# Third and fourth pass of a graph kernel: one-hot blocks compared as 16-bit integers, half a tile per quad

### Which function is being tuned?

```python
def _L2_gnn_ref(feat, weight, bias, src, dst):          # third pass
    ...
    msg = feat[src] * ci[src, None]
    agg = jax.ops.segment_sum(msg, dst, num_segments=N) * cj[:, None]
    h = jnp.where(in_deg[:, None] > 0, agg, feat)
    return jnp.matmul(h, weight) + bias

def _L3_gnn_ref(x, edge_index, edge_weight, W, bias, gamma, beta):   # fourth pass
    h = x @ W
    msgs = h[src] * edge_weight[:, None]
    agg = jax.ops.segment_sum(msgs, dst, num_segments=x.shape[0])
    ...
x = _layernorm(x + _L2_gnn_ref(...), axis=-1)
x = _layernorm(x + _L3_gnn_ref(...), axis=-1)
```

### Which lines change?

The one-hot blocks are compared as 16-bit integers. `away` now has two 16-bit copies in SBUF (in the `msg` buffer that these passes leave free), one less zero and one less 3200; `hundreds` becomes a resident array of 25 rows of 128 16-bit integers, laid over `rank_last` and `src_lo`. A picked tile is fetched in two halves of 25 and 24 blocks, one half a quad, which makes 94 picked tiles a pass where there were 84; each of them is a gather less for GpSimd. The two one-hot inputs now both lie in SBUF and both have 2-byte elements.

```diff
@@ -21,6 +21,7 @@
 F32 = mybir.dt.float32
 BF16 = mybir.dt.bfloat16
 I32 = mybir.dt.int32
+I16 = mybir.dt.int16
 AX_X = mybir.AxisListType.X
 
 
@@ -109,23 +110,20 @@
     assert TAIL > 14
 
     PARTS = 3
-    BLOCKS = 22
-    BEGIN = 5
+    HALF = -(-NT // 2)
+    BEGIN = 6
 
     def last_turn(g):
 
-        return BEGIN + ((g + 1) * NT - 1) // BLOCKS
+        return BEGIN + 2 * g + 1
 
     picked = [last_turn(g) + 2 for g in range(NQ) if last_turn(g) + 2 < TAIL * GQ]
     order_of = {q: g for g, q in enumerate(picked)}
     pieces = [[] for _ in range(NQ)]
-    for q in range(BEGIN, TAIL * GQ):
-        lo, hi = (q - BEGIN) * BLOCKS, min((q - BEGIN + 1) * BLOCKS, len(picked) * NT)
-        while lo < hi:
-            end = min(hi, (lo // NT + 1) * NT)
-            pieces[q].append((lo // NT, lo % NT, end - lo // NT * NT))
-            lo = end
-    assert all(2 * (q - 1) * CT + 2 * CT >= min(NT, (q - BEGIN + 1) * BLOCKS) for q in range(BEGIN, BEGIN + 3))
+    for g in range(len(picked)):
+        pieces[BEGIN + 2 * g].append((g, 0, HALF))
+        pieces[BEGIN + 2 * g + 1].append((g, HALF, NT))
+    assert 2 * BEGIN * CT >= HALF and 2 * (BEGIN + 1) * CT >= NT
 
     def pieces_before(q):
 
@@ -176,8 +174,8 @@
         ones = sb("ones", [P, P])
         x_nodes = sb("x_nodes", [P, NT, F])
         rank_col = sb("rank_col", [P, ET])
-        rank_last = sb("rank_last", [P, ET])
-        src_lo = sb("src_lo", [P, ET])
+        rank_src = sb("rank_src", [P, 2 * ET])
+        rank_last, src_lo = rank_src[:, 0:ET], rank_src[:, ET:2 * ET]
         src_hi = sb("src_hi", [P, ET])
         starts = sb("starts", [1, ET], I32)
         offs = sb("offs", [1, ET], I32)
@@ -259,7 +257,9 @@
         stage = carve(4 * CT * F).rearrange("p (b t f) -> p b t f", b=4, t=CT)
         left = carve(CT * F).rearrange("p (t f) -> p t f", t=CT)
         src_row = carve(2 * P).bitcast(I32).rearrange("p (b e) -> p b e", b=2)
-        hundreds = carve(NT)
+        assert HALF * P <= 4 * ET and 2 * P <= 2 * TQ * AGG
+        hundreds = rank_src[:, 0:HALF * P // 2].bitcast(I16).rearrange("p (t e) -> p t e", t=HALF)
+        away = [msg[:, k].rearrange("p j w -> p (j w)")[:, 0:P].bitcast(I16).rearrange("p (h e) -> p h e", h=2) for k in range(2)]
         found = spare[:, NT * 2 * F:NT * 2 * F + NT * P // 2].bitcast(BF16).rearrange("p (t e) -> p t e", t=NT)
         assert NT * 2 * F + NT * P // 2 <= 2 * NP
 
@@ -300,7 +300,6 @@
         hist = bank[6][:, 0:NT]
         weight_of = [bank[k][:, TQ * F:TQ * SC].rearrange("p (j h) -> p j h", j=TQ) for k in range(2)]
         beta_row = bank[7][:, 256:256 + F]
-        away = [bank[7][:, P:2 * P], bank[7][:, 256 + F:256 + F + P]]
 
         def quad(b, w):
             return b[:, 0:TQ * w].rearrange("p (j f) -> p j f", j=TQ)
@@ -1613,11 +1612,14 @@
                 for g, lo, hi in pieces[q]:
                     if lo == 0:
                         wait(dve, src_in[g % 2], ((s.n - 2) * len(range(g % 2, len(picked), 2)) + g // 2 + 1) * 16)
-                        st.did(dve.tensor_scalar(away[g % 2], src_row[:, g % 2, :], iota_col[:, 0:1], None, ALU.subtract))
+                        st.did(dve.tensor_scalar(away[g % 2][:, 0, :], src_row[:, g % 2, :], iota_col[:, 0:1], None, ALU.subtract))
+                        st.did(dve.tensor_scalar(away[g % 2][:, 1, :], src_row[:, g % 2, :], iota_col[:, 0:1], float(HALF * P),
+                                                 ALU.subtract, ALU.subtract))
                         st.settle()
                         dve.sem_inc(away_done.sem, 1)
-                    dve.tensor_tensor(found[:, lo:hi, :], away[g % 2].rearrange("p (o e) -> p o e", o=1).to_broadcast([P, hi - lo, P]),
-                                      over(hundreds[:, lo:hi], P), ALU.is_equal).then_inc(found_done.sem, 1)
+                    part = 1 if lo else 0
+                    dve.tensor_tensor(found[:, lo:hi, :], away[g % 2][:, part:part + 1, :].to_broadcast([P, hi - lo, P]),
+                                      hundreds[:, 0:hi - lo, :], ALU.is_equal).then_inc(found_done.sem, 1)
 
             def take(s, q, k):
 
@@ -1632,7 +1634,7 @@
                     if 0 <= c < NC:
                         make_exact(s, c)
 
-            st.did(dve.tensor_scalar(hundreds, iota_s[:, 0:NT], float(P), None, ALU.mult))
+            st.did(dve.tensor_scalar(hundreds, over(iota_s[:, 0:HALF], P), float(P), None, ALU.mult))
             st.settle()
             dve.memset(x_two_t[F:F1, :, :], 1.0).then_inc(ones_row, 1)
             dve.memset(acc[F:F1, 0:NP], 1.0).then_inc(ones_row, 1)
```

### What did one profiled run look like?

One profiled execution on the slowest core, in us unless ns is written; L12 is line 12 of the kernel. 1 busy time (PEld: TensorE's weight loads), 2 busy tenths in 40 slices (PEclk: granted clock), 3 DMA queues, 4 the chain that ended last, 5 costly groups with the idle time before them and its releaser, 6 DMA issues.

```text
span 5150.4 us, 73837 instructions
## 1 busy us (share of the span) xinstructions
PE 3482.6 (68%) x23274; PEld 2999.8 (58%) x23274; DVE 3185.8 (62%) x4887; ACT 1554.0 (30%) x5102; POOL 3049.8 (59%) x3198
## 2 busy tenths in 40 slices
PE   6666666666756555666655688777775577777775
PEld 6666666666655555655653566555554455555554
DVE  3555555555555555555556677777774677777775
ACT  1112221212233333333335232111222333333333
POOL 4555555555536666666664666666665556666664
PEclk7666667676668787777777799999996789999997
DMA  6555555555432222222221211111112111111111
GB/s 191 157 141 142 143 142 142 141 142 140 136 96 83 83 82 83 83 82 83 84 81 50 51 38 39 39 39 40 39 39 59 43 36 38 40 39 39 39 39 45
DMA packets 369201, 418.61 MB, mean 81 GB/s; under 512 B 225184, under 2 KB 283155, under 8 KB 368733
## 3 DMA queue, kind: packets, MB, share of 16 engines
q0 software_dynamic: 127744, 237.31, 17.7%
q1 hardware_dynamic: 241085, 176.58, 12.5%
HBM read 393.83 MB, written 19.77 MB: 80 GB/s over the span
## 4 chain that ended last, share of the span: by engine, by line
DVE 32%; PE 27%; another core or an unknown queue 23%; issue 11%; ACT 3%; DMA 1%; SPq 1%; POOL 1%; ACTq 0%; DVEq 0%; POOLq 0%
DVE spare L1619 15%; PE bank L742 9%; PE bank L941 8%; DVE same L1383 4%; DVE first_only L1383 2%; PE bank L756 2%; DVE first_only L1522 2%; PE bank L755 2%; DVE prod L1452 1%; DVE score L1454 1%; DVE prod L1450 1%; PE bank L839 1%; DVE first_only L1391 1%; PE bank L846 1%
## 5 line engine op out<-in xcount | busy, mean ns | idle before, releaser
L1619 DVE TENSOR_TENSOR spare<-bank,first_only 128x2816 bf16<-128x2816 f32 (+14 forms) x536 | 1180.3, 2202 | 399.8 <-remote 273.8
L644 POOL DMA_INDIRECT rows<-kv_table,src_idx x832 | 791.4, 951 | 622.3 <-DVE msg L1462 368.0
L941 PE MATMUL bank<-acc_max,spare 128*128 128x288 bf16 x6048 | 899.9, 300 | 304.0 <-issue 226.8
L644 POOL DMA_INDIRECT rows<-pair_table,src_idx x832 | 788.9, 948 | 521.6 <-issue 210.3
L644 POOL DMA_INDIRECT rows<-h_table,src_idx x748 | 709.6, 949 | 458.1 <-issue 204.5
L742 PE MATMUL bank<-same,rows 128*96 128x128 f32 x4992 | 751.2, 300 | 311.7 <-issue 133.0
L644 POOL DMA_INDIRECT rows<-ci_table,src_idx x748 | 709.2, 948 | 423.0 <-issue 194.1
L941 PEld LDWEIGHTS bank<-acc_max,spare 128*128 128x128 bf16 x6048 | 595.3, 102 | 548.6 <-issue 286.1
L1046 ACT COPY acc<-bank 96x511 f32 (+1 forms) x832 | 479.0, 576 | 1357.9 <-remote 1091.2
L742 PEld LDWEIGHTS bank<-same,rows 128*96 128x96 f32 x4992 | 663.9, 183 | 372.8 <-issue 316.1
L742 PE MATMUL bank<-same,msg 128*105 128x128 f32 x1664 | 363.6, 390 | 401.6 <-ACT acc L1048 393.0
(11 more groups left out here) (185 smaller groups left out, 4311.6 us busy)
## 6 DMA issues: line engine op xcount, KB each, us to landing
first_only<-in_attr_cols SPq DMA_DIRECT2D x104, 384.0 KB
first_only<-q_table SPq DMA_DIRECT2D x832, 48.0 KB
first_only<-rank_rows SPq DMA_DIRECT2D x104, 256.0 KB
first_only<-keep_rows SPq DMA_DIRECT2D x104, 192.0 KB
rows<-kv_table,src_idx POOLq DMA_INDIRECT x832
rows<-pair_table,src_idx POOLq DMA_INDIRECT x832
rows<-ci_table,src_idx POOLq DMA_INDIRECT x748
rows<-h_table,src_idx POOLq DMA_INDIRECT x748
```

The lines of the kernel that those rows point to most:

```text
L644: pool.indirect_dma_start(rows[:, k, j, 0:width], None, table, bass.IndirectOffsetOnAxis(ap=src_idx[:, t:t + 1], axis=0)).then_inc(rows_in ...
L941: mm = pe.matmul(bank[g % 2][:, 0:PARTS * F], found[:, t, :], exact(t)[:, 0, :], start=(t == 0), stop=(t == NT - 1), skip_group_check=True)
L1619: dve.tensor_tensor(found[:, lo:hi, :], away[g % 2].rearrange("p (o e) -> p o e", o=1).to_broadcast([P, hi - lo, P]), over(hundreds[:, lo: ...
```

### How long did it take before?

| | before |
|---|---|
| time, median of 3 runs | 5140.23 us |
| the profiled execution | 5152.22 us, span 5150.4 us |
| TensorE matmul busy | 3482.6 us (68%) |
| VectorE busy | 3185.8 us (62%) |
| GpSimd busy | 3049.8 us (59%) |
| ScalarE busy | 1554.0 us (30%) |
| VectorE L1619, 536 instructions | 1180.3 us busy, 15% of the span on the chain that ended last |
| GpSimd L644 on the tables of passes 3 and 4, 748 instructions each | 709.2 and 709.6 us busy |

### What did the forecast say?

It took GpSimd, its gathers delayed by the compare, as the new bound at 5.4 to 5.5 us a quad: 0.1 us above the old pace over 376 quads, less slack, about 25 us lost, so 5165 us, range 5000 to 5290 us.

### Did it help?

Run time went up by 1.1%.

The kernel after the change takes 5202.23 us (median of 9 runs, 5191.02 to 5222.88), against 5143.21 us before (10 runs): ratio 1.0114, 95% interval 1.0098 to 1.013. That is 59 us slower; I had forecast 5165 us, 25 us slower.

The account below looks back on a forecast made before the run.

Parts of the forecast that it names:

- The hold-up as a mechanism: Gathers on GpSimd: one begun during a VectorE instruction with two SBUF inputs waits for its end, taking 1.29 us, not 0.95.
- The hold-up's size: A 1.8 us compare a quad against gathers 1.25 us apart delays one by 0.6 to 1.8 us, 1.2 us on average.
- GpSimd as the bound after the change: In the changed passes GpSimd needs 4.9 to 6.2 us a quad, likely 5.4 to 5.5, and becomes the bound.
- The compare's time: VectorE's compare of 25 blocks takes about 1.8 us with 16-bit inputs, against 3.5 us at the old rate.
- What sets the pace: Before the change no engine is full; VectorE's long compare ahead of TensorE's fetch sets the 5.26 us a quad.
- The gain without hold-up: The faster compare alone brings a quad to about 4.9 us, saving some 0.35 us over 2 x 188 quads, 130 us.
- TensorE's own need: TensorE's summed busy time a quad: 4.3 us before the change, 4.7 us after, its fetch growing to 24.5 / 22.
- The sum: Net over 376 quads: 0.1 us a quad above the old pace, less GpSimd's slack, about 25 us lost.
- slack: The part where GpSimd has time to spare, taken off the loss over 376 quads, with no size given.

### Why the direction was right and the size was wrong

**The main cause.** The change made the kernel 59 us slower because its compare, now with both inputs in SBUF, holds up GpSimd's gathers, and the gathers are what these passes wait for. With one input of the same 16-bit compare moved to PSUM and all else kept, but for one small copy more, a gather took 0.95 us in place of 1.19 and the kernel 5109.8 us in place of 5202.2: the hold-up costs 92 us. Moving one input of the kernel before from PSUM to SBUF, and nothing else, made it 5598.1 us, 9% slower, with gathers of 1.48 us.

**The step that failed.** The prediction took VectorE's long compare ahead of TensorE's fetch for what sets the 5.26 us a quad. So it expected 4.9 us a quad from the faster compare, and charged the hold-up, once GpSimd had become the bound, 0.1 us a quad or 25 us net. The runs showed that the gathers had set the pace already. Without hold-up the changed kernel still took 5.23 us a quad; with it the pace in 3100 to 3400 us went from 5.22 to 5.51 us, and the kernel lost 59 us net, 0.16 us a quad over the 376 quads.

**The change's own gain was 33 us.** Without the hold-up the changed kernel is 33 us faster than the one before (5109.8 against 5142.3), and 33 less 92 is the 59 us lost. Part of the 33 us are the 20 gathers fewer, which at 1.49 us each would be 30. But the new schedule alone, with the old compare and the same 20 gathers fewer, gained only 14 us (5127.9), so the rest came with the faster compare; how the two share the gain is not settled.

**The hold-up as a mechanism: right.** I had read from a 0.56 us instruction that a gather begun inside a VectorE instruction with two SBUF inputs goes on only when that ends. After the change 373 gathers show it: they end 0.81 to 0.83 us after the compare in which they began, up to 2.6 us after their start. Before it, with one input in PSUM, none of 909 gathers begun inside a compare was held up. The Trainium skill (SBUF — State Buffer, "Who interferes with whom") has a VectorE instruction with two SBUF inputs contend with a GpSimd instruction that reads SBUF; and in the section "SBUF: two separate sides" it has the lock held for the whole instruction. The traces agree as far as they go: a gather's indices lie in SBUF, and it went on only when the whole compare was over; that the reading of the indices is what waits was tested by no run. The compare cut in five, with the same bytes read from the same places, brought the gathers to 0.98 us and the kernel to 5107.0 us.

**The hold-up's size: too high.** I put it at 1.2 us a quad. The gathers of both passes are busy 356 us longer than with the input in PSUM (1754.2 against 1398.5 us), which over 376 quads with a compare is 0.95 us a quad.

**GpSimd as the bound after the change: right.** In 3200 to 3400 us of the changed kernel its gathers and the 0.30 us between them fill 194.7 of the 200 us.

**The compare's time: right.** I expected 1.8 us, twice the old rate; it took 1.83 us for 3200 elements, where the 32-bit one with the same blocks took 3.49 us. The Trainium skill (VectorE: DVE Perf Modes, "Mode 2×_1P") has two results a cycle for 16-bit inputs of a two-input operation, and the traces agree with twice the old rate. The compare kept it with one input in PSUM too (1.82 us).

**What sets the pace: wrong.** I held that no engine was full and that VectorE's long compare ahead of TensorE's fetch set the 5.26 us a quad. Longer compares (3.4 us, the new schedule alone) left the pace at 5.2 us and the time at 5127.9 us. Three gathers in every quad, with the old compare kept, made a quad 4.46 us and the kernel 6.8% faster. In every kernel without hold-up that issues three or more gathers a quad, they come one each 1.46 to 1.51 us in the third pass, whether a quad has three, or three and four in turn; the second pass, with four a quad, has 1.50 us.

**The gain without hold-up: wrong.** I took 4.9 us a quad and 130 us saved, from TensorE's 4.7 us of summed busy time. The pace stayed at 5.23 us. TensorE's own need was overestimated as well: with two gathers a quad it ran without a gap at 3.87 us.

**The sum.** It does not follow from its own terms: GpSimd's need of 5.4 to 5.5 us a quad lies 0.14 to 0.24 us above the 5.26 us of then, which over 376 quads is 50 to 90 us, and the sum charged 0.1 us and took off more for slack without a number. The slack was real, but it covered only part of the hold-up: with it GpSimd's gathers are busy 356 us longer and idle 273 us less (595.7 against 868.9); the difference, 83 us, is near the 92 us of the run. The nearness of 5165 to 5202 us is in part luck, two errors that cancel: the gain was put at 130 us and was 33, and the hold-up's price, which a net loss of 25 us then puts at 155 us, was 92.

**What stays open.** Why a gather costs 1.49 us when GpSimd issues one in 1.25 us. After six to eight gathers GpSimd waits some 2 us, and TensorE then shows gaps between its matmuls, in steps of about 0.7 us, while the engines that wait for it go on late. With two gathers a quad TensorE's gaps are gone; with 14 load-and-multiply pairs a quad for 24.5 the time fell by only 0.7%. The DMA engines, on the mean of all 16, are busy for a share of 0.17 to 0.22 in these stretches, and no run told the delivery of the gathers from the release of their buffers. TensorE's granted clock was lower with the hold-up too (0.89 against 0.97); it came back with the pace in the runs without hold-up, and no run told what it added to the 92 us.

### What carries over to other kernels?

Before moving an operand from PSUM to SBUF for a faster VectorE mode, look at what GpSimd does meanwhile: here one SBUF input held up no gather, and with a second one a gather that began inside the instruction stood still until it ended. If both must be there, cut the instruction in pieces shorter than the gathers' pitch (0.48 us pieces left 0.98 us a gather), or keep one 16-bit input in PSUM, which cost no speed here. And find the pace of a pipelined pass by taking away units of each engine's work, gathers first, rather than by summing busy times: GpSimd, busy 63% of the stretch before the change, was the engine whose gathers the others waited for.

### What did the runs show of the hardware that was not expected?

- A 16-bit compare of 3200 elements runs as fast with one input in PSUM (1.82 us) as with both in SBUF (1.83 us).
- Indirect gathers of 128 rows kept to 1.46 to 1.51 us each in two row widths (192 numbers a row in the second pass, 96 in the third) and at DMA shares of 0.29 and 0.17. In 4200 to 4500 us, in the fourth pass, they came one each 1.53 us before the change (196 in 300 us) and 1.50 us with the differences in PSUM (200).
- TensorE's granted clock, near its level of 2.4 GHz (0.97) in 3100 to 3400 us before the change, was 0.89 with the hold-up, where the multiplication of gathered rows stood idle 20.6 us in 200 for 3.3 before. It was 1.00 with two gathers a quad, where TensorE had no gap; with the waits gone by the input in PSUM it was 0.96 again.
